# A fused MoE and attention kernel: in the fifth slot of each step the value products ahead of the transposes

## The chip, the cores and the metric

The kernel runs on one core of one Trainium2 chip. The metric is the time of one execution on the device in microseconds (us): the median of three runs before the change is 196.93 us (196.74 to 197.12). A profile is one further execution, with times of every instruction.

## What is computed

`x` is (2, 512, 128): two batches of 512 tokens. The reference adds two blocks to it, one after the other:

```python
x = x + moe(x, cond, ...)          # 8 experts, 2 taken per token, and a shared one
xn = layernorm(x, g_in)
q = (xn @ Wq) * 64 ** -0.5         # 16 heads of 64
k, v = xn @ Wkv                    # one key and one value head for all, and a null key and value ahead
sim = q @ k.T + bias               # causal, and masked by mask_BxS
attn = softmax(sim)
out = (attn @ v) @ Wo
x = x + layernorm(out, g_out)
```

The change touches the attention alone, where most of the time is spent: scores, softmax, the product with the values, the projection.

## The kernel before

The program is written engine by engine (one block each for SyncE, GpSimd, ScalarE, VectorE and TensorE), with semaphores between them. An engine works through its instructions in the order written, and an instruction that waits holds all that stand behind it on that engine. So the order in the text is the schedule.

The attention is a loop over 8 pairs of heads `p` and over 2 batches `b`: 16 steps, numbered here n = 2p + b from 0 to 15, so that even steps are batch 0 and odd steps batch 1. One more round, `p == PAIRS`, drains the pipeline. Only the lower triangle of the 512 x 512 scores is made. Each step has five slots `i` = 0 to 4 (`SLOTS`). In slot `i`

- TensorE makes the scores of the slot's units (`UNITS`; 512 columns in all, in one or two units, each of two matmuls: high part with `q_both` and `k_hi`, rest with `q_one` and `k_lo`) in one of two banks (`S_BANK`), `scores`, L1119;
- VectorE adds the bias, takes the row's minimum into `neg_max` and writes `neg_s` (`score_slot`, L830; the profile shows L844);
- ScalarE takes the exponentials into `probs` with the row sums (`exp_slot`, L599; L607). `probs` has the name `hidden` in the rows, since it lies in that buffer.

The probabilities are turned by TensorE in blocks of 128 x 128, four to a slot (`transposes`, L1134; L1141), into one of two banks (`T_BANK`), and copied from there to `probsT` (`evacuate`, L253) by ScalarE (L267) or VectorE (L269), by turns: `(b + i) % 2 == 0` is ScalarE's. The transposes run `LAG` = 4 slots behind the scores: slot 4 turns block 0 of its own step, slots 0 to 3 turn blocks 1 to 4 of the step before. So block 0 of an even step is ScalarE's to copy, block 0 of an odd step VectorE's. Block `k` of a step can be turned when block `k` - 2, which used the same bank, has been copied (the wait in L1138), and blocks 2 to 4 want all exponentials of their step.

`weigh_values` (L1148) multiplies the five copied blocks of the step before with the values: sixteen matmuls in three pieces, once a step in slot 4. Its weights are 64 columns wide (`128*64` in the rows), all the others 128. Each piece waits for the copies it reads; the last one (`PIECES`) for that of block 4, which was turned in slot 3. VectorE then normalises the result with the inverse sums (`normalise`, L869; L876) in slot 1 of the next step, and TensorE projects it in slot 3 (`project`, L1209). The queries of the next step are made in slot 2, split by ScalarE (L571) and VectorE (L779) in slot 3.

TensorE's order in slot 4 before the change: scores, transposes of block 0, value products. Behind them come slot 0's scores of the next step and the transposes of block 1. ScalarE's in slot 4: the copy of block 0 (even steps), then the slot's exponentials. VectorE's in slot 4: the minimum of the scores, then the copy of block 0 (odd steps).

In the drain round nothing is scored. TensorE turns the last step's blocks 1 and 2, projects step 14, turns blocks 3 and 4 and the inverse sums, and then makes the last value products and the last projection. VectorE's order there: the copy of step 15's block 0 (still slot 4 of step 15), `normalise` of step 14 (L932), the copy of block 2, the inverse sums and the closing norm.

```python
if done and (done[1] + done[2]) % 2 == 0:      # ScalarE, L638
    evacuate(act, *done)
if p < PAIRS:
    exp_slot(p, b, i)
```

Of the kernel before, what the change touches and what calls it, by code (L numbers as in the profile page):

```python
# [5 lines left out]
def moe_then_attention_program(nc, x, cond, score_bias, keep_mask, wt, wg, w_gate, w_up, w_down,  # L6
# [21 lines left out]
    PAIRS = H // 2  # L28
# [15 lines left out]
    SLOTS = len(UNITS)  # L44
# [11 lines left out]
    PIECES = [([0], (0, 2)), ([1, 3], (1, 3)), ([2], (4,))]  # L56
# [4 lines left out]
    with ctx:  # L61
# [163 lines left out]
        def back(p, b, steps):  # L225

            q, c = p - (steps + 1 - b) // 2, (b + steps) % 2
            return None if not 0 <= q < PAIRS else (q, c)
# [7 lines left out]
        def following(p, b):  # L236

            q, c = (p, 1) if b == 0 else (p + 1, 0)
            return (q, c) if q < PAIRS else None

        def ordinal(p, b):
            return B * p + b

        def any_step(p, b, least):

            return ordinal(p, b) >= least
# [6 lines left out]
        def evacuate(engine, p, b, i):  # L253

            n = ordinal(p, b)
            engine.wait_ge(t_ps, SLOTS * n + i + 1)
            if i < 2 and any_step(p, b, 2):
                engine.wait_ge(pv_ps, len(PIECES) * n - len(PIECES))
            par = (b + i) % 2
            if i == SLOTS - 1:  # L260
                to = probsT[:, b, :, at_j[2]:at_j[2] + 2 * P]
                src = T_BANK[par][:].rearrange("p (h c) -> p h c", h=2)
            else:
                to = probsT[:, b, i // 2, (i % 2) * S:(i % 2 + 1) * S]
                src = T_BANK[par][:]
            if par == 0:
                nc.scalar.activation(to, src, ACT.Copy).then_inc(evac_a, 1)  # L267
            else:
                nc.vector.tensor_copy(to, src).then_inc(evac_v, 1)  # L269
# [239 lines left out]
        def _(act):  # L509
# [55 lines left out]
            def queries_hi(p, b, psum):  # L565
                act.wait_ge(q_ps[b], p + 1)
                if p > 0:
                    act.wait_ge(s_ps, SLOTS * ordinal(p - 1, b) + SLOTS)
                for h in range(2):
                    own = slice(h * D, (h + 1) * D)  # L570
                    nc.scalar.activation(q_both[h][own, half(b)], psum[own, :], ACT.Copy, scale=float(D) ** -0.5).then_inc(qhi_ok[b], 1)  # L571
# [27 lines left out]
            def exp_slot(p, b, i):  # L599

                n = ordinal(p, b)
                for at, (h, t, off) in enumerate(UNITS[i]):
                    w = (t + 1) * P
                    act.wait_ge(neg_ok, NU * n + before[i] + at + 1)
                    if i == 0 and any_step(p, b, 2):
                        act.wait_ge(t_ps, SLOTS * n - SLOTS)
                    nc.scalar.activation(probs[:, b, h, at_t[t]:at_t[t] + w], neg_s[:, (b + i) % 2, off:off + w], ACT.Exp,  # L607
                                         bias=neg_max[:, b, h * QT + t:h * QT + t + 1], scale=-1.0,
                                         accum_out=row_sum[:, b, h * QT + t:h * QT + t + 1]).then_inc(exp_ok, 1)

            def inverse_copied(p, b):

                act.wait_ge(wide_ps, b + 1)
                act.wait_ge(head_ok, ordinal(p, b) - 1)
                nc.scalar.activation(inv_wide[:, b, :], X_BANK[:], ACT.Copy).then_inc(wide_ok, 1)

            def null_weight(p, b):

                act.wait_ge(gap_ok, ordinal(p, b) + 1)
                nc.scalar.activation(null_exp[:, b, :], null_gap[:, b, :], ACT.Exp).then_inc(nexp_ok, 1)  # L620

            def body(p, par, j):
                for b in range(B):
                    for i in range(SLOTS):
                        last, two = back(p, b, 1), back(p, b, 2)
                        if two == (PAIRS - 1, B - 1) and i == 0:
                            inverse_copied(*two)
                        if (p, b, i) == (PAIRS - 1, B - 1, SLOTS - 1):
                            inverse_copied(*last)
                        if p == PAIRS and last and i == 0:  # L630
                            null_weight(*last)
                        if i == 3 and p < PAIRS and following(p, b):
                            queries_hi(*following(p, b), X_BANK)
                        if (p, b) == (0, 0):
                            if i == 2:
                                keys_hi(1, bank[2])
                        done = lagged(p, b, i, LAG)
                        if done and (done[1] + done[2]) % 2 == 0:  # L638
                            evacuate(act, *done)
                        if p < PAIRS:  # L640
                            exp_slot(p, b, i)
                        if p < PAIRS and last and i == 0:
                            null_weight(*last)

# [306 lines left out]
        def _(pe):  # L951
# [196 lines left out]
            def weigh_values(p, b, piece):  # L1148

                n = ordinal(p, b)  # L1150
                tiles_k, banks = PIECES[piece]
                for i in banks:
                    evacuated(pe, p, b, i)
                if piece == 0 and any_step(p, b, 1):
                    pe.wait_ge(head_ok, n)
                for k in tiles_k:
                    w = (QT - k) * P
                    for h in range(2):
                        last = mm(PV_BANK[h * D:(h + 1) * D, k * P:S], v_sb[:, b * QT + k, :],
                                  probsT[:, b, h, at_j[k]:at_j[k] + w], k == 0, k == 2, loose=True)  # L1160
                last.then_inc(pv_ps, 1)
# [59 lines left out]
            def second_batch(i):  # L1221

                if i == 2:
                    pe.wait_ge(xnTl_ok, 2)
                    pe.wait_ge(v_ok, 1)
                    pe.wait_ge(negnull_ok, 1)
                    keys(1, bank[2])
                    values_made(1, bank[4])
                if i == 3:
                    pe.wait_ge(qlo_ok[0], 2)  # L1230
                    pe.wait_ge(qone_ok[0], 2)
                    queries(0, 1, 0, X_BANK)
                    pe.wait_ge(kl_ok, B)

            def body(p, par, j):
                for b in range(B):
                    for i in range(SLOTS):
                        one, two = back(p, b, 1), back(p, b, 2)
                        if (p, b, i) == (0, 1, 0):
                            null_value(1)  # L1240
                        if p < PAIRS:
                            scores(p, b, i)
                        done = lagged(p, b, i, LAG)
                        drain = p == PAIRS
                        if i == 3 and two and not drain:
                            project(*two)
                        if (p, b) == (0, 0):
                            second_batch(i)
                        if done:
                            transposes(*done)  # L1250
                        if drain and (b, i) == (0, 3):
                            inverse_wide(1)
                        if (p, b, i) == (PAIRS - 1, B - 1, 3):
                            inverse_wide(0)
                        if i == SLOTS - 1 and one and not drain:
                            for piece in range(len(PIECES)):
                                weigh_values(*one, piece)
                        if drain and (b, i) == (0, 1):
                            project(*two)
                        if drain and (b, i) == (0, 4):  # L1260
                            weigh_last(0)
                            weigh_last(1)
                            project_last()
                        if i == 2 and p < PAIRS and following(p, b) and (p, b) != (0, 0):
                            q, c = following(p, b)
                            pe.wait_ge(wq_split, q + 1)
                            pe.wait_ge(*((qlo_ok[0], 2 * q + 2) if c == 1 else (qlo_ok[1], 2 * q)))
                            queries(q, c, q % 2, X_BANK)
                        if p == 0 and b == 1:
                            if i == 4:  # L1270

                                pe.wait_ge(v_ok, B)
                                pe.wait_ge(negnull_ok, B)
# [26 lines left out]
```

## Time and profile before

| what | us |
|---|---|
| median of three runs | 196.93 |
| the profiled execution | 197.6 |
| its span, first to last instruction | 195.9 |
| TensorE matmuls busy | 186.3 |
| TensorE weight loads busy | 145.5 |
| VectorE busy | 163.1 |
| ScalarE busy | 139.2 |
| GpSimd busy | 69.8 |

The attention loop takes the span from about 45 to 183 us; a step is about 8.8 us. The profiled execution took 197.6 us, of which 195.9 lie between its first and its last instruction. PE stands for matmuls on TensorE, PEld for its weight loads, DVE for VectorE, ACT for ScalarE. Records of matmuls overlap, since the next one enters before the last has left; start to start is what one costs.

### The profile page before, as it was taken

How to read it: one execution, taken by the hardware profiler on the slowest of the kernel's cores; microseconds unless marked ns; L12 is line 12 of the kernel's file. 1: busy time of each engine (PE TensorE's matmuls, PEld its weight loads, DVE VectorE, ACT ScalarE, POOL GpSimd, SP SyncE). 2: the span in 40 equal slices, each digit the busy share in tenths (PEclk: the TensorE clock that was granted, in tenths of full speed). 3: DMA queues.
4: the chain of work that ended last, by engine and by line, in shares of the span. 5: the costliest groups of instructions: out<-in, count | busy, mean ns of one | idle time of the engine just before them, and what ended most of it. 6: DMA issues, size and time to landing. Idle time of an engine off the chain costs nothing.

```text
span 195.9 us, 4183 instructions
## 1 busy us (share of the span) xinstructions
PE 186.3 (95%) x1263; PEld 145.5 (74%) x1264; DVE 163.1 (83%) x489; ACT 139.2 (71%) x386; POOL 69.8 (36%) x168
## 2 busy tenths in 40 slices
PE   7999999999999999999999999999999999998980
PEld 2688789869669696876878696868778696967750
DVE  6668677788999798979897897989898898987685
ACT  2724533458998787968787887879697977978440
POOL 7362895200460352216123503522161333021243
PEclk9999999999999999999999999999999999999997
DMA  4849900000028203710650273055117401010003
GB/s 143 227 105 288 323 21 0 0 5 0 0 59 247 83 3 85 243 54 21 170 192 5 62 241 83 3 129 204 54 50 210 125 2 58 3 55 3 0 0 109
DMA packets 20244, 17.95 MB, mean 92 GB/s; under 512 B 5877, under 2 KB 16254, under 8 KB 20222
## 3 DMA queue, kind: packets, MB, share of 16 engines
q1 hardware_dynamic: 19422, 17.29, 30.4%
q10 hardware_dynamic: 800, 0.39, 0.7%
q8 instruction: 10, 0.16, 0.3%
q14 instruction: 12, 0.10, 0.2%
HBM read 16.93 MB, written 0.75 MB: 90 GB/s over the span
## 4 chain that ended last, share of the span: by engine, by line
PE 79%; DVE 10%; DMA 3%; issue 3%; ACT 2%; POOL 0%; DVEq 0%; SPq 0%
PE bank L953 62%; PE bank L1141 15%; DMA inv_dram<-inv_rows 2%; DVE neg_s L844 2%; DMA inv_wide<-inv_dram 2%; DVE xn L894 1%; ACT hidden L607 1%; DVE headsT L876 1%; DVE probsT L269 1%; ACT q_both L571 1%; PE bank L973 1%; PE bank L1077 1%; DVE stats L882 1%; PE bank L1206 0%; DVE q_both L779 0%
## 5 line engine op out<-in xcount | busy, mean ns | idle before, releaser
L607 ACT ACTIVATE hidden<-neg_s,neg_max 128x512 f32<-128x512 f32 (+3 forms) x128 | 70.9, 555 | 17.5 <-DVE neg_max L844 15.4
L844 DVE CUSTOM_DVE_ANT_0 neg_s<-bank,bias_sb,neg_null_now 128x512 f32<-128x512 f32 (+3 forms) x128 | 65.7, 547 | 12.3 <-PE bank L953 11.8
L1141 PE MATMUL bank<-ident,hidden 128*128 128x128 f32 x320 | 48.5, 275 | 0.1
L953 PE MATMUL bank<-k_hi,q_both 128*128 128x512 f32 (+3 forms) x128 | 45.2, 359 | 1.5 <-DVE neg_max L844 1.2
L1141 PEld LDWEIGHTS bank<-ident,hidden 128*128 128x128 f32 x320 | 36.5, 141 | 2.6 <-issue 0.4
L953 PE MATMUL bank<-probsT,v_sb 128*64 128x256 f32 (+3 forms) x264 | 38.0, 431 | 0.0
L953 PE MATMUL bank<-k_lo,q_one 65*128 65x512 f32 (+3 forms) x128 | 37.5, 323 | 0.0
L953 PEld LDWEIGHTS bank<-k_hi,q_both 128*128 128x128 f32 x128 | 24.2, 189 | 11.0 <-issue 5.4
L267 ACT ACTIVATE probsT<-bank 128x512 f32<-128x512 f32 x40 | 23.6, 589 | 8.7 <-PE bank L1141 8.4
L953 PEld LDWEIGHTS bank<-probsT,v_sb 128*64 128x64 f32 x264 | 16.4, 136 | 17.2 <-issue 15.4
L269 DVE COPY probsT<-bank 128x512 f32<-128x512 f32 x40 | 27.5, 687 | 1.4 <-PE bank L1141 0.6
L480 POOL CAST q_one<-q_both 64x512 fp32r<-64x512 f32 x30 | 18.2, 607 | 26.7 <-ACT q_both L571 24.2
L953 PEld LDWEIGHTS bank<-k_lo,q_one 65*128 65x128 f32 x128 | 24.4, 190 | 0.5
L607 ACT ACTIVATION_READ_ACCUMULATOR hidden<-neg_s,neg_max 128x1 f32 x128 | 24.0, 188 | 0.0
L779 DVE SCALAR_TENSOR_TENSOR q_both<-bank,q_both 64x512 fp32r<-64x512 f32 x32 | 22.0, 688 | 1.3 <-ACT q_both L571 0.4
L571 ACT ACTIVATE q_both<-bank 64x512 fp32r<-64x512 f32 x32 | 18.7, 585 | 2.7 <-PE bank L953 2.3
L953 PEld LDWEIGHTS bank<-wo_sb,headsT 128*128 128x128 f32 x128 | 16.7, 191 | 1.5 <-DVE xn L894 0.3
L953 PE MATMUL bank<-wo_sb,headsT 128*128 128x128 f32 x128 | 17.0, 276 | 0.0
L465 POOL TENSOR_TENSOR full_sum<-row_sum,null_exp 128x8 f32<-128x8 f32 x16 | 3.2, 200 | 34.2 <-ACT null_exp L620 34.2
L388 POOL TENSOR_SCALAR_AFFINE_SELECT bias_sb<-bias_sb 128x256 f32<-128x256 f32 x32 | 11.9, 407 | 1.0 <-DVE inv_sum L853 1.0
L876 DVE TENSOR_TENSOR headsT<-bank,inv_wide 128x512 f32<-128x512 f32 x15 | 10.3, 686 | 1.7 <-PE bank L953 1.3
L458 POOL TENSOR_TENSOR null_gap<-neg_max,neg_null_now 128x8 f32<-128x8 f32 x16 | 3.2, 202 | 22.0 <-DVE neg_max L844 22.0
(156 smaller groups left out, 242.4 us busy)
## 6 DMA issues: line engine op xcount, KB each, us to landing
bias_sb<-fside_16xSxS_dram SPq DMA_DIRECT2D x8, 512.0 KB, 5.9
inv_wide<-inv_dram SPq DMA_DIRECT2D x28, 128.0 KB, 2.9
bias_sb<-fside_16xSxS_dram SPq DMA_DIRECT2D x8, 384.0 KB, 4.6
bias_sb<-fside_16xSxS_dram SPq DMA_DIRECT2D x8, 256.0 KB, 4.1
bias_sb<-fside_16xSxS_dram SPq DMA_DIRECT2D x8, 128.0 KB, 2.6
wq_sb<-L_cond_Wq_dram SPq DMA_DIRECT2D x1, 512.0 KB, 3.5
wo_sb<-L_cond_Wo_dram SPq DMA_DIRECT2D x1, 512.0 KB, 9.1
out_dram<-x_sb SPq DMA_DIRECT2D x3, 128.0 KB, 1.8
```

The lines of the kernel that those rows point to most:

```text
L267: nc.scalar.activation(to, src, ACT.Copy).then_inc(evac_a, 1)
L269: nc.vector.tensor_copy(to, src).then_inc(evac_v, 1)
L388: pool.affine_select(out=diagonal, in_=diagonal, compare_op=ALU.is_ge, fill=NEG, base=0, pattern=[[0, 2], [-1, P]], channel_multiplier=1). ...
L458: pool.tensor_tensor(null_gap[:, b, :], neg_max[:, b, :], neg_null_now[:, b, :], ALU.subtract).then_inc(gap_ok, 1)
L480: pool.tensor_copy(q_one[h][0:D, half(b)], q_both[h][h * D:(h + 1) * D, half(b)].bitcast(f32)).then_inc(qone_ok[b], 1)
L571: nc.scalar.activation(q_both[h][own, half(b)], psum[own, :], ACT.Copy, scale=float(D) ** -0.5).then_inc(qhi_ok[b], 1)
L607: nc.scalar.activation(probs[:, b, h, at_t[t]:at_t[t] + w], neg_s[:, (b + i) % 2, off:off + w], ACT.Exp, bias=neg_max[:, b, h * QT + t:h * ...
L779: nc.vector.scalar_tensor_tensor(out=q_both[h][other, half(b)], in0=psum[own, :], scalar=float(D) ** -0.5, in1=q_both[h][own, half(b)].bit ...
L844: nc.vector.tensor_tensor_reduce(out=neg_s[:, (b + i) % 2, off:off + w], in0=S_BANK[(b + i) % 2][:, off:off + w], in1=bias_sb[:, par, h, a ...
L876: nc.vector.tensor_tensor(headsT[:, half(b)], PV_BANK[:], inv_wide[:, b, :], ALU.mult).then_inc(head_ok, 1)
L953: return nc.tensor.matmul(o, a, b, start=start, stop=stop, skip_group_check=loose)
L1141: last = nc.tensor.transpose(T_BANK[(b + i) % 2][:, cols(c)], probs[:, b, h, at:at + P], ident[:])
```

## The change

Two edits. On TensorE, in slot 4, `weigh_values` of the step before now stands directly behind the scores, and the transposes of the step's own block 0 behind it. The drain round is left as it was; so is slot 4 of step 0, which has no value products. On ScalarE, in slot 4 of every step in the loop, the exponentials now stand ahead of the copy of block 0. This has an effect in even steps, step 0 among them, since in odd steps VectorE copies block 0. VectorE's order is unchanged. No instruction is added or removed.

```diff
@@ -635,10 +635,13 @@
                         done = lagged(p, b, i, LAG)
-                        if done and (done[1] + done[2]) % 2 == 0:
+                        behind = i == SLOTS - 1 and p < PAIRS
+                        if done and (done[1] + done[2]) % 2 == 0 and not behind:
                             evacuate(act, *done)
                         if p < PAIRS:
                             exp_slot(p, b, i)
+                        if done and (done[1] + done[2]) % 2 == 0 and behind:
+                            evacuate(act, *done)
@@ -1246,15 +1249,15 @@
                             second_batch(i)
+                        if i == SLOTS - 1 and one and not drain:
+                            for piece in range(len(PIECES)):
+                                weigh_values(*one, piece)
                         if done:
                             transposes(*done)
                         if drain and (b, i) == (0, 3):
                             inverse_wide(1)
                         if (p, b, i) == (PAIRS - 1, B - 1, 3):
                             inverse_wide(0)
-                        if i == SLOTS - 1 and one and not drain:
-                            for piece in range(len(PIECES)):
-                                weigh_values(*one, piece)
```

## Rows read from the trace of the kernel before

**Rows 1.** The page: the chain that ended last, shares of the span by engine.

```profile
PE 79%; DVE 10%; DMA 3%; issue 3%; ACT 2%; POOL 0%; DVEq 0%; SPq 0%
```

**Rows 2.** The waits: engine, tile, line, releaser; us in total, times, longest.

```profile
DVE probsT L269 <- PE bank L1141: 0.6, 2, 0.3
```

**Rows 3.** The timeline of PE, step 7's slot 4 onward: start, length, line, tiles, count.

```profile
108.95 0.28 PE L953 MATMUL bank<-k_lo,q_one 65*128 65x128 f32 x1
109.06 0.62 PE L1141 MATMUL bank<-ident,hidden 128*128 128x128 f32 x4
109.61 2.37 PE L953 MATMUL bank<-probsT,v_sb 128*64 128x512 f32 x16
...
112.25 0.40 PE L953 MATMUL bank<-k_lo,q_one 65*128 65x512 f32 x1
112.48 0.60 PE L1141 MATMUL bank<-ident,hidden 128*128 128x128 f32 x4
112.84 0.42 PE L953 MATMUL bank<-k_hi,q_both 128*128 128x384 f32 x1
113.10 0.34 PE L953 MATMUL bank<-k_lo,q_one 65*128 65x384 f32 x1
...
113.83 0.37 PE L953 MATMUL bank<-k_hi,q_both 128*128 128x256 f32 x1
```

**Rows 4.** The timeline of PEld, both sides of the value products; idle before in brackets.

```profile
109.61 0.20 PEld L953 LDWEIGHTS bank<-probsT,v_sb 128*64 128x64 f32 x4 [0.17 <-issue]
...
111.91 0.19 PEld L953 LDWEIGHTS bank<-k_hi,q_both 128*128 128x128 f32 x1 [0.39 <-issue]
```

**Rows 5.** The timeline of PE, step 15's slot 4 and the drain round.

```profile
180.86 2.37 PE L953 MATMUL bank<-probsT,v_sb 128*64 128x512 f32 x16
183.16 1.09 PE L1141 MATMUL bank<-ident,hidden 128*128 128x128 f32 x8
184.09 1.09 PE L953 MATMUL bank<-wo_sb,headsT 128*128 128x128 f32 x8
185.02 1.04 PE L1141 MATMUL bank<-ident,hidden 128*128 128x128 f32 x8
185.89 0.60 PE L1206 MATMUL bank<-ident,inv_rep 128*128 128x128 f32 x4
```

**Rows 6.** The timeline of DVE, step 7's slot 4 and step 8's slot 0.

```profile
111.39 0.68 DVE L269 COPY probsT<-bank 128x512 f32<-128x512 f32 x1
112.68 0.75 DVE L844 CUSTOM_DVE_ANT_0 neg_s<-bank,bias_sb,neg_null_now 128x512 f32<-128x512 f32 x1 [0.60 <-PE bank L953]
```

**Rows 7.** The timelines of ACT and PE: steps 7 and 8, slots 3 and 4; block 2's transposes.

```profile
109.68 0.60 ACT L267 ACTIVATE probsT<-bank 128x512 f32<-128x512 f32 x1
...
119.39 0.60 ACT L267 ACTIVATE probsT<-bank 128x512 f32<-128x512 f32 x1
...
120.95 0.39 ACT L607 ACTIVATE hidden<-neg_s,neg_max 128x128 f32<-128x128 f32 x1
...
122.24 0.62 PE L1141 MATMUL bank<-ident,hidden 128*128 128x128 f32 x4
```

**Rows 8.** The timelines of ACT and PEld, step 0's slot 4 and behind it.

```profile
50.24 0.60 ACT L267 ACTIVATE probsT<-bank 128x512 f32<-128x512 f32 x1
...
51.89 0.71 ACT L607 ACTIVATE hidden<-neg_s,neg_max 128x512 f32<-128x512 f32 x1
52.03 0.42 PEld L1141 LDWEIGHTS bank<-ident,hidden 128*128 128x128 f32 x4 [0.20 <-ACT hidden L607]
```

**Rows 9.** The timeline of DVE, step 15's slot 4 and the drain round.

```profile
181.31 0.69 DVE L269 COPY probsT<-bank 128x512 f32<-128x512 f32 x1
183.28 0.69 DVE L876 TENSOR_TENSOR headsT<-bank,inv_wide 128x512 f32<-128x512 f32 x1 [1.28 <-PE bank L953]
184.29 0.69 DVE L269 COPY probsT<-bank 128x512 f32<-128x512 f32 x1 [0.32 <-PE bank L1141]
184.90 0.19 DVE L853 RECIPROCAL inv_sum<-full_sum 128x8 f32<-128x8 f32 x1
```

## The prediction

> **What bounds the kernel now.** I read the chain that ended last first: 79% of the span is PE [rows 1], and the page has PE busy for 186.3 of 195.9 us. Then the timeline of PE over a step: in steps 1 to 14 one matmul follows the other with hardly a wait between them. So the loop's pace is TensorE's, and a step costs the distance from one stretch of value products to the next, on average (180.86 - 109.61) / 8 = 8.9 us [rows 3, 5]. VectorE waits for TensorE, not it for VectorE: 0.60 us for step 8's first scores [rows 6]. So two questions decide. What does the new order save on TensorE in a step? And where does the later copy of block 0 hold somebody who has no time to spare?
>
> **TensorE in the middle of a step.** The number of matmuls stays, and with it the 16 value products (109.61 to 111.91, 2.30 us [rows 3, 4]). What can change are the two joints, where the weights change between 128 columns and 64. The weight loads show that there nothing is loaded ahead: PEld is idle for 0.17 us on the way in and 0.39 us on the way out [rows 4]. The first load on the far side starts 0.07 us before the recorded end of the last matmul on the near side, whichever kind it is: transposes end at 109.06 + 0.62 = 109.68, the load is at 109.61; value products end at 111.98, the load is at 111.91 [rows 3, 4]; in the drain they end at 183.23, and transposes follow at 183.16 [rows 5].
>
> The way in: the last score matmul ends at 108.95 + 0.28 = 109.23 [rows 3]. By the same 0.07 the value products start at 109.16, which is 0.45 us before 109.61.
>
> The way out: before, from the first load of the scores at 111.91 to the transposes of block 1 at 112.48 there are 0.57 us [rows 3, 4]. After, the transposes come first. Four of them cost 0.36 us (112.48 to 112.84 [rows 3]), and behind value products 0.06 more: in the drain eight take 0.93 us there (183.16 to 184.09) and 0.87 elsewhere (185.02 to 185.89) [rows 5]. Then the scores behind transposes: the high part of 384 columns takes 0.26 us (112.84 to 113.10), 512 columns are 0.06 more (records of 0.34 and 0.40), the rest takes 0.23 (112.25 to 112.48) [rows 3]. Sum 0.42 + 0.55 = 0.97, against 0.57: 0.40 us later.
>
> So a step gains 0.45 - 0.40 = 0.05 us; with the rounding of eight rows 0.05 to 0.08, and I take 0.065. Steps 1 to 14 make 14 x 0.065 = **0.91 us gained**. No joint from scores into value products is in the trace, so the way in is bounded: the record of 0.28 us for 128 columns holds some 0.06 us in which the matmul waited for its own weights; if the joint counts from there, the gain is about 0.12 us a step (1.7 us); if this joint is dearer than the others by what I count as gained, it is nothing.
>
> The Trainium skill, "TensorEngine Tiling (Array Packing)", Key Properties, speaks against the edit: a change of tiling mode drains the engine, and there are two such changes a step in either order. The rows agree that both joints are exposed. By that rule alone the step gains nothing, and the sum below would lack its first term.
>
> **The copy of block 0 in odd steps (VectorE).** Its place in VectorE's queue is unchanged, but its transposes now end later. In step 7 VectorE is free at 111.39 and copies at once [rows 6]. After, the transposes start at 109.16 + 2.30 = 111.46, their last record ends at 111.46 + 0.06 + 0.60 = 112.12, and the copy starts near 112.15, 0.76 us late. Behind it stands slot 0's bias and minimum. It waits today until 112.68 for its scores; it would start at 112.15 + 0.61 = 112.76. The scores of slot 2, at 113.83, need its result, today at 112.68 + 0.75 = 113.43 [rows 3, 6]. Of the 0.40 us between, the 0.08 and the 0.065 are used: no TensorE stall, cost nothing. If that cover went, each 0.1 us over it would cost 0.1 in seven steps.
>
> **The copy of block 0 in even steps (ScalarE).** Left ahead of the exponentials it would block them, so it moves behind. The last exponential of step 8's fifth slot starts at 120.95 and is 0.39 long: the copy runs from 121.34 to 121.94, where today it is at 119.39. Block 2's transposes, in the same bank, start at 122.24 [rows 7]. With 0.1 us for the signal and the load there are about 0.2 us, less the 0.065: covered, cost nothing. Of all covers in the loop this is the thinnest. Exponentials of the next slot 0 start after 122.2 anyway.
>
> **Step 0 has no such cover.** There is no value product there, so nothing is gained, but the copy is still moved. Today ScalarE copies at 50.24 in its wait for VectorE, and block 2's transposes load at 52.03, released by an exponential [rows 8]. After, the copy takes the place of the instruction at 51.89 and ends at 52.49; with 0.05 us for the signal the load is at 52.53: **0.5 us lost**, and TensorE, busy from there on, doesn't regain it.
>
> **The end has no cover either.** In step 15 VectorE copies block 0 at 181.31, long before anybody needs it [rows 9]. After, value products start 0.45 us earlier, the transposes at 182.70, and their last record ends at 183.36. VectorE, which is strictly in order, copies from 183.40 to 184.09, and only then normalises step 14, from 184.00 to 184.69 (the instruction behind a copy starts 0.61 us after it, as 184.90 after 184.29); today that runs from 183.28 to 183.97 [rows 9]. The projection of step 14, today at 184.09 [rows 5], waits for it. Block 2's transposes wait for the copy too, to 184.14, and are done by 184.65. So the projection is late by 184.69 - 183.97 = **0.72 us**. Behind it TensorE goes on without a pause to the last value products, and the end is a chain from there. I take all 0.72; if the later work had slack, it would be less, down to perhaps 0.4.
>
> **Sum.** -0.91 + 0.5 + 0.72 = +0.3 us. The profiled execution took 197.6 us, 195.9 of span and 1.7 around it; it would become 197.9. It lies 0.67 above the median of 196.93, and I put the same difference on the median: **197.2 us**.
>
> **Rivals.** *The joint is better than I count* (0.12 us a step): -1.7 + 1.2 = -0.5, 196.4 us. For it: the record of the last score matmul holds a wait of its own. Against it: three joints in the rows fit the recorded end. *The joint saves nothing*: +1.2 us, 198.1. For it: the count of joints is unchanged, and this kind of joint isn't in the trace. Against it: all that are there cost the same. *ScalarE's copy becomes the bound*, slower: the place is block 2's transposes in the seven even steps 2 to 14. The slack is 0.13 us; from there each 0.1 us that the exponentials of the fifth slot slip costs 0.7 us in all; slipping by the 0.08 us that VectorE starts later, it is still within; by 0.25 us the time would be 198.0. *It doesn't do what it says*: the third piece of the value products waits for the copy of block 4, and an earlier start would only wait there. That piece is the last 256 of 1280 columns, so it comes some 1.8 us after the start, at about 110.9; in step 7 ScalarE makes that copy from 109.68 to 110.28 [rows 7]. So no; if it waited at the start, the step would lose what it gains, as in the second rival.
>
> **How the numbers follow.** The forecast (196.8 to 197.6) has 0.5, the better joint 0.18, the joint that saves nothing 0.2, the copy as the bound with its kin 0.12. The range reaches from 196.4 to 198.1. About 0.2% (0.4 us) is what a measurement can tell from no change: faster than 196.54 holds 0.18; within, to 197.32, the greater part of the forecast, 0.44; slower 0.38.
>
> **What would show it.** Right: in step 7 value products start 0.2 us after the last score matmul instead of 0.66; the distance from stretch to stretch falls by some 0.065 us; VectorE's waits for transposes (0.6 us in 2 now [rows 2]) become some 7 us in 8; block 2's transposes of step 0 wait about 0.7 us, for ScalarE's copy; in the drain PE pauses for about half a us ahead of block 2's transposes. Wrong: waits of PE for ScalarE's copies in even steps; a step that is as long as before; a drain that is not longer.

## The result, and the profile after

| | before | after |
|---|---|---|
| median, 20 runs each | 197.12 us | 197.66 us |
| after to before | | 1.0029, 95% interval 1.0016 to 1.0043 |
| the profiled execution | 197.6 us | 197.58 us |
| its span | 195.9 us | 195.9 us |

The changed kernel is slower by 0.29%, or 0.57 us (0.32 to 0.85). The two profiled executions don't show this: they take the same time. The one of before is slow for its kernel. It holds one wait of VectorE for a transfer, in step 5, which the profile after hasn't got:

```profile
DVE headsT L876 <- DMA inv_wide<-inv_dram: 0.4, 1, 0.4
```

In that step (91.94 from 82.60) the distance between two stretches of value products is 9.34 us, in step 9 it is 9.00, in the other odd steps from 3 to 13 it is 8.87 or 8.88, in the even ones 8.79 or 8.80. The longer steps 5 and 9 are 0.6 us that the executions of the other kernels below don't have, so step is compared with step here, not span with span.

**The joints.** PE in step 7 of the changed kernel, from the last score matmul of slot 4 to the transposes of block 1 (start, length, line, tiles, count):

```profile
108.88 0.27 PE L956 MATMUL bank<-k_lo,q_one 65*128 65x128 f32 x1
109.08 2.37 PE L956 MATMUL bank<-probsT,v_sb 128*64 128x512 f32 x16
111.39 0.66 PE L1144 MATMUL bank<-ident,hidden 128*128 128x128 f32 x4
111.80 0.48 PE L956 MATMUL bank<-k_hi,q_both 128*128 128x512 f32 x1
112.11 0.40 PE L956 MATMUL bank<-k_lo,q_one 65*128 65x512 f32 x1
112.35 0.60 PE L1144 MATMUL bank<-ident,hidden 128*128 128x128 f32 x4
```

Against [rows 3]: from the last score matmul to the value products 0.20 us, where it was 0.66. From the end of the stretch (111.39) to block 1's transposes 0.96, where it was 0.57. From the last score matmul to block 1's transposes that is 3.47 us instead of 3.53. The next stretch but one starts 17.53 us after this one:

```profile
126.61 2.37 PE L956 MATMUL bank<-probsT,v_sb 128*64 128x512 f32 x16
```

**VectorE** waits for the transposes in odd steps, as the waits say (engine, tile, line, releaser: us in total, times, longest) and the timeline around step 7's slot 4:

```profile
DVE probsT L269 <- PE bank L1144: 6.8, 9, 2.0
```

```profile
112.08 0.69 DVE L269 COPY probsT<-bank 128x512 f32<-128x512 f32 x1 [0.68 <-PE bank L1144]
112.69 0.74 DVE L847 CUSTOM_DVE_ANT_0 neg_s<-bank,bias_sb,neg_null_now 128x512 f32<-128x512 f32 x1
```

The total was 0.6 us in 2 waits [rows 2]. The scores' minimum, which waited 0.60 us for TensorE [rows 6], now follows the copy without a wait: the wait has changed its place, and no step has become longer by it.

**Step 0.** ScalarE and PE behind the fifth slot of step 0, in the order of time:

```profile
51.60 0.39 ACT L607 ACTIVATE hidden<-neg_s,neg_max 128x128 f32<-128x128 f32 x1
...
52.11 0.60 ACT L267 ACTIVATE probsT<-bank 128x512 f32<-128x512 f32 x1
```

```profile
51.80 0.27 PE L956 MATMUL bank<-k_lo,q_one 65*128 65x128 f32 x1
52.85 0.63 PE L1144 MATMUL bank<-ident,hidden 128*128 128x128 f32 x4 [0.78 <-ACT probsT L267]
```

Block 2's transposes wait 0.78 us for the copy that ends at 52.71. It stands in the place where [rows 8] have an exponential. From the last score matmul to these transposes it is 1.05 us; in the kernel before it is 0.34:

```profile
51.70 0.27 PE L953 MATMUL bank<-k_lo,q_one 65*128 65x128 f32 x1
52.04 0.66 PE L1141 MATMUL bank<-ident,hidden 128*128 128x128 f32 x4
```

**The end.** PE, then VectorE, in step 15's slot 4 and the drain round:

```profile
179.65 2.37 PE L956 MATMUL bank<-probsT,v_sb 128*64 128x512 f32 x16
181.95 1.09 PE L1144 MATMUL bank<-ident,hidden 128*128 128x128 f32 x8
183.49 0.63 PE L1144 MATMUL bank<-ident,hidden 128*128 128x128 f32 x4 [0.44 <-DVE probsT L269]
183.99 1.16 PE L956 MATMUL bank<-wo_sb,headsT 128*128 128x128 f32 x8
184.99 1.04 PE L1144 MATMUL bank<-ident,hidden 128*128 128x128 f32 x8
```

```profile
182.65 0.69 DVE L269 COPY probsT<-bank 128x512 f32<-128x512 f32 x1 [1.99 <-PE bank L1144]
183.26 0.68 DVE L879 TENSOR_TENSOR headsT<-bank,inv_wide 128x512 f32<-128x512 f32 x1
```

From the value products to the start of the projection's record it is 4.34 us, where it was 3.23 [rows 5]. The end of the normalisation, which the projection waits for, has moved further: it comes 4.29 us after the value products (183.26 + 0.68), where it was 3.11 [rows 5, 9], 1.18 later. The projection's record starts sooner behind it (0.05 us for 0.12) and is longer by as much (1.16 for 1.09), so the 1.18 is there again at the transposes of blocks 3 and 4: 5.34 us after the value products, where it was 4.16 [rows 5]. 0.46 of the 1.18 is the earlier start of the value products, which leaves 0.72 lost.

### The profile page after: what moved, and what is told of

It reads as the page before. It is cut to its first block, busy times and chain, and to the rows that moved or that the text cites. A ratio compares the mean times of both kernels' runs of the same rounds, so it can differ in the third digit from the quotient of the medians.

```text
span 195.9 us, 4184 instructions
## 1 busy us (share of the span) xinstructions
PE 185.8 (95%) x1264; PEld 146.4 (75%) x1264; DVE 163.1 (83%) x489; ACT 139.3 (71%) x386; POOL 70.3 (36%) x168
## 4 chain that ended last, share of the span: by engine, by line
PE 85%; DVE 9%; ACT 2%; issue 2%; POOL 0%; DVEq 0%
PE bank L956 64%; PE bank L1144 18%; DVE xn L897 1%; ACT hidden L607 1%; DVE neg_s L847 1%; PE bank L976 1%; DVE probsT L269 1%; ACT q_both L571 1%; PE bank L1080 1%; DVE stats L885 1%; PE bank L1209 0%; DVE q_both L782 0%; DVE xnT_lo L790 0%; DVE hidden L697 0%; POOL rstd L394 0%
## 5 line engine op out<-in xcount | busy, mean ns | idle before, releaser
L1144 PE MATMUL bank<-ident,hidden 128*128 128x128 f32 x320 | 49.0, 276 | 1.2 <-ACT probsT L267 0.8
L956 PE MATMUL bank<-k_hi,q_both 128*128 128x512 f32 (+3 forms) x128 | 44.6, 354 | 1.2 <-DVE neg_max L847 0.9
L530 ACT ACTIVATE leaky<-bank 128x512 f32<-128x512 f32 x10 | 6.0, 597 | 7.2 <-PE bank L956 7.2
```

Of the source, the lines that this page charges most:

```text
L530: nc.scalar.activation(leaky[:, s % 2, :], GATE_BANK[s % 2][:], ACT.Prelu, alpha=SLOPE).then_inc(leaky_ok, 1)
L956: return nc.tensor.matmul(o, a, b, start=start, stop=stop, skip_group_check=loose)
L1144: last = nc.tensor.transpose(T_BANK[(b + i) % 2][:, cols(c)], probs[:, b, h, at:at + P], ident[:])
```

## Experiments

All ratios are to the kernel before, run on the same chip.

**ScalarE's edit alone.**

```diff
-                        if done and (done[1] + done[2]) % 2 == 0:
+                        behind = i == SLOTS - 1 and p < PAIRS
+                        if done and (done[1] + done[2]) % 2 == 0 and not behind:
                             evacuate(act, *done)
                         if p < PAIRS:
                             exp_slot(p, b, i)
+                        if done and (done[1] + done[2]) % 2 == 0 and behind:
+                            evacuate(act, *done)
```

> Only ScalarE's edit: in every step's fifth slot the exponentials ahead of the copy of block 0; TensorE's order as before. Theory A (the ends cost, the middle gains): step 0's block-2 transposes wait for the copy, about 0.67 us as in the changed kernel; in even steps 2 to 14 the copy ends near 122.05 on the clock of the kernel before, ahead of the transposes at 122.24, so nothing more is lost, and nothing gained: +0.67 us, ratio 1.0034. Theory B (what costs in the changed kernel is ScalarE's later copy in every even step): a wait of TensorE in seven more steps, +1 us or more, ratio 1.005 and up.

Measured: 197.54 us, 1.0036 (1.0019 to 1.0053). PE of this kernel behind step 0's fifth slot, and three stretches of value products in the middle:

```profile
51.44 0.27 PE L956 MATMUL bank<-k_lo,q_one 65*128 65x128 f32 x1
52.49 0.63 PE L1144 MATMUL bank<-ident,hidden 128*128 128x128 f32 x4 [0.78 <-ACT probsT L267]
...
109.57 2.37 PE L956 MATMUL bank<-probsT,v_sb 128*64 128x512 f32 x16
118.37 2.37 PE L956 MATMUL bank<-probsT,v_sb 128*64 128x512 f32 x16
127.24 2.37 PE L956 MATMUL bank<-probsT,v_sb 128*64 128x512 f32 x16
```

The same wait of 0.78 us stands at step 0, and steps in the middle take 8.80 and 8.87 us, by turns, as they do in the kernel before. So the edit costs where there are no value products to cover it, and only there. The time alone would leave room for theory B, whose 1.005 lies in the interval; the length of the steps refutes it.

**ScalarE's edit in step 0 alone.** The line that goes is that of ScalarE's edit alone.

```diff
-                        behind = i == SLOTS - 1 and p < PAIRS
+                        behind = i == SLOTS - 1 and p < PAIRS and p == 0
```

> The kernel before, with ScalarE's edit in step 0's fifth slot alone. Theory A: +0.67 us, ratio 1.0034, the wait of block 2's transposes in step 1 for ScalarE's copy, with all later steps as before. Theory B (the loop takes the delay up again): ratio 1.000.

Measured: 197.40 us, 1.0029 (1.0015 to 1.0044). The wait is the same:

```profile
52.86 0.63 PE L1144 MATMUL bank<-ident,hidden 128*128 128x128 f32 x4 [0.78 <-ACT probsT L267]
```

Nothing later takes it up: from these transposes to step 1's value products it is 4.07 us, in the kernel before 4.10, the steps behind are as long as before, and the interval excludes no change.

**TensorE's edit in step 15 alone.** ScalarE's order is that of before.

```diff
+                        early = (p, b) == (PAIRS - 1, B - 1)
+                        if i == SLOTS - 1 and one and not drain and early:
+                            for piece in range(len(PIECES)):
+                                weigh_values(*one, piece)
                         if done:
                             transposes(*done)
...
-                        if i == SLOTS - 1 and one and not drain:
+                        if i == SLOTS - 1 and one and not drain and not early:
```

> The kernel before, with TensorE's edit in step 15's fifth slot alone. Theory A: the distance from that slot's scores to the last projection grows from 9.17 to 9.88 us: +0.71 us, ratio 1.0036; VectorE's copy of block 0 waits about 2 us, and step 14's normalisation stands behind it. Theory B (the drain has slack for it): ratio 1.000 to 1.001.

Measured: 197.30 us, 1.0022 (1.0006 to 1.0037). The interval holds the 0.36% expected, just, and excludes no change; it also reaches into theory B's 1.000 to 1.001, so the trace has to decide. PE and VectorE in this kernel's drain:

```profile
179.21 2.37 PE L956 MATMUL bank<-probsT,v_sb 128*64 128x512 f32 x16
181.51 1.09 PE L1144 MATMUL bank<-ident,hidden 128*128 128x128 f32 x8
182.20 0.69 DVE L269 COPY probsT<-bank 128x512 f32<-128x512 f32 x1 [1.99 <-PE bank L1144]
182.81 0.68 DVE L879 TENSOR_TENSOR headsT<-bank,inv_wide 128x512 f32<-128x512 f32 x1
183.04 0.63 PE L1144 MATMUL bank<-ident,hidden 128*128 128x128 f32 x4 [0.44 <-DVE probsT L269]
```

Counted from the value products, it is the drain of the changed kernel to within 0.01 us. The last projection starts at 188.38 here, 9.17 us after the value products, in the changed kernel also 9.17, before 7.99: 1.18 later, of which the earlier start takes back 0.46. So 0.72 us are lost, and theory B falls.

**Both ends left alone: the edits in the middle.** Step 0 keeps ScalarE's order of before, step 15 TensorE's. Of the diff only the two conditions are shown; they are used as in the experiments above.

```diff
+                        behind = i == SLOTS - 1 and p < PAIRS and p > 0
...
+                        early = (p, b) != (PAIRS - 1, B - 1)
```

> Both edits, but step 0 keeps ScalarE's old order and step 15 keeps TensorE's old order. Theory A: the two costs at the ends (0.67 and 0.71 us) are gone, the gain in steps 1 to 14 stays (about 0.07 us a step, 0.98 in all): -1.0 us, ratio 0.995, faster than both kernels. Theory B (the joints save nothing that reaches the end; the loop's gain in the trace is made of two DMA waits that the kernel before happened to have): ratio 0.999 to 1.001.

Measured: 195.98 us, 0.9951 (0.9936 to 0.9967). This beats both kernels; before it was 197.07 in the same runs. Three stretches and the end:

```profile
107.78 2.37 PE L956 MATMUL bank<-probsT,v_sb 128*64 128x512 f32 x16
116.53 2.37 PE L956 MATMUL bank<-probsT,v_sb 128*64 128x512 f32 x16
125.34 2.37 PE L956 MATMUL bank<-probsT,v_sb 128*64 128x512 f32 x16
...
178.91 2.37 PE L956 MATMUL bank<-probsT,v_sb 128*64 128x512 f32 x16
182.14 1.09 PE L956 MATMUL bank<-wo_sb,headsT 128*128 128x128 f32 x8
```

Two steps take 17.56 us where ScalarE's edit alone has 17.67, and from the value products to the projection it is 3.23 us again. The gain of the joints reaches the end; theory B falls. The -1.0 us is a little more than the 0.91 that the steps of the changed kernel give; the interval is 0.65 to 1.26.

**TensorE's edit alone.** ScalarE still copies ahead of the exponentials.

```diff
+                        if i == SLOTS - 1 and one and not drain:
+                            for piece in range(len(PIECES)):
+                                weigh_values(*one, piece)
                         if done:
                             transposes(*done)
...
-                        if i == SLOTS - 1 and one and not drain:
-                            for piece in range(len(PIECES)):
-                                weigh_values(*one, piece)
```

> Only TensorE's edit; ScalarE still copies block 0 ahead of the fifth slot's exponentials. Theory A: in even steps the copy now waits for the later transposes (their last record ends near 120.8 on the clock of the changed kernel's step 8) and holds the exponentials by about 1.1 us; block 2's transposes, which want these, wait some 0.4 us in seven steps, about 2.5 us; less 0.98 for the joints, plus 0.71 at the end: +2.2 us, ratio 1.011. Theory B (ScalarE has the time; its edit only costs step 0): -0.3 us, ratio 0.999.

Measured: 198.48 us, 1.0082 (1.0057 to 1.0106). ScalarE and PE around the end of step 8:

```profile
121.14 0.60 ACT L267 ACTIVATE probsT<-bank 128x512 f32<-128x512 f32 x1 [1.44 <-PE bank L1144]
121.64 0.60 ACT L607 ACTIVATE hidden<-neg_s,neg_max 128x384 f32<-128x384 f32 x1
...
121.76 0.42 PE L956 MATMUL bank<-k_hi,q_both 128*128 128x384 f32 x1
122.77 0.66 PE L1144 MATMUL bank<-ident,hidden 128*128 128x128 f32 x4 [0.23 <-ACT hidden L607]
```

ScalarE waits 1.44 us for the transposes, and block 2's transposes then wait for its exponentials: from the first scores of that slot, at 121.76, to the transposes it is 1.01 us, where it is 0.61 without the wait. The mechanism is that of theory A; the size was less, 1.6 us (1.1 to 2.1) for 2.2. The trace has two reasons. The six odd steps 3 to 13 take 9.15 us each, where the changed kernel's take 8.81: 0.34 lost for a wait of 0.40, which the next experiment explains. And step 15 takes 9.25 us, in the changed kernel 9.24, so it loses nothing: slot 3's scores wait there for VectorE anyway, and start 0.67 us after the transposes ahead of them, in the changed kernel 1.07. Six steps pay, not seven. Six times 0.34, less 0.91 and plus 0.72, is 1.85 us, inside the interval.

**ScalarE's copy between the two exponentials.** As the kernel with both ends left alone, and in even steps from 2 on the copy stands between the exponentials of the fifth slot. The lines that go are that kernel's.

```diff
+                    if between and at == 0:
+                        evacuate(act, *between)
...
-                            exp_slot(p, b, i)
-                        if done and (done[1] + done[2]) % 2 == 0 and behind:
-                            evacuate(act, *done)
+                            exp_slot(p, b, i, done if behind and (done[1] + done[2]) % 2 == 0 else None)
```

> The kernel with both ends left alone, and in even steps ScalarE's copy between the two exponentials of the fifth slot, not behind both. It removes the 0.03 us by which block 2's transposes wait for the copy in seven steps. Theory A (these odd steps are paced by VectorE, whose minimum the scores of slot 3 wait for, so the 0.03 us comes back there): the wait in slot 1 goes, the one in slot 3 grows from 0.04 to about 0.08, time as without this edit, ratio to the kernel before 0.995. Theory B (each wait of TensorE counts): 0.2 us less than that, ratio 0.994, and a step shorter by 0.03 us in the trace.

Measured: 196.05 us, 0.9956 (0.9935 to 0.9976), as without it. PE of step 9, in the kernel with both ends left alone, and then with the copy between, there with the weight load of slot 3's scores (PEld) and its wait:

```profile
120.65 0.27 PE L956 MATMUL bank<-k_lo,q_one 65*128 65x128 f32 x1
120.80 0.63 PE L1144 MATMUL bank<-ident,hidden 128*128 128x128 f32 x4
...
122.89 0.43 PE L956 MATMUL bank<-k_hi,q_both 128*128 128x512 f32 x1
...
123.39 1.06 PE L956 MATMUL bank<-wo_sb,headsT 128*128 128x128 f32 x8
```

```profile
121.07 0.28 PE L956 MATMUL bank<-k_lo,q_one 65*128 65x128 f32 x1
121.18 0.62 PE L1144 MATMUL bank<-ident,hidden 128*128 128x128 f32 x4
...
123.23 0.19 PEld L956 LDWEIGHTS bank<-k_hi,q_both 128*128 128x128 f32 x1 [0.24 <-DVE neg_max L847]
123.26 0.48 PE L956 MATMUL bank<-k_hi,q_both 128*128 128x512 f32 x1
...
123.81 1.05 PE L956 MATMUL bank<-wo_sb,headsT 128*128 128x128 f32 x8
```

In slot 1 block 2's transposes come 0.15 us after the last score matmul with the copy behind, and 0.11 with it between. In slot 3 the scores take 0.50 us (122.89 to 123.39) and 0.55 (123.26 to 123.81): what is saved in slot 1 is waited for in slot 3. In step 8 of the kernel with both ends left alone, an even step, slot 3's scores take 0.46. So these odd steps are paced by VectorE, whose minimum slot 3's scores want, and TensorE has some 0.09 us in each to spare (0.55 - 0.46). Theory A holds, and it also says why the waits of 0.40 us in the experiment before cost only 0.34 a step: part of each falls into time that TensorE would have waited anyway.

## Why the prediction was right

**The way in, 0.45 us earlier.** Right: 0.46. The value products start 0.07 us before the recorded end of the last score matmul (108.88 + 0.27 = 109.15), as at the three joints that were in the rows. The other end, 0.12 us a step, is out.

**The way out, 0.40 us later.** Right: 0.96 - 0.57 = 0.39. So a step gains 0.46 - 0.39 = 0.07 us. Over two steps it is 17.67 - 17.53 = 0.14 (from 109.08 to 126.61 in the changed kernel). From step 1's value products to step 14's it is 113.95 us, where ScalarE's edit alone has 114.80: 0.85 over thirteen steps, so 0.91 over fourteen, the sum forecast.

The rows say where it comes from. Going in, four transposes in front of the value products take 0.55 us where four between scores take 0.36 [rows 3], so that joint costs 0.19; the last score matmul in front of them takes 0.20, and 0.11 in front of transposes [rows 3], so this one costs 0.09. Going out, transposes behind the value products take 0.41 (111.39 to 111.80) for 0.36, 0.05 more; scores' first matmul took 0.34 there (111.91 to 112.25 [rows 3, 4]) and takes 0.31 behind transposes (111.80 to 112.11), 0.03 more. That is 0.22 us before and 0.14 after, 0.07 but for the rounding.

The Trainium skill's rule on tiling modes ("TensorEngine Tiling (Array Packing)", Key Properties) is borne out in that both joints are still exposed: the first weight load behind each starts with its matmul, at 109.08 and 111.38, not ahead of it. But it does not follow that the order is indifferent: what stands on either side of the drain is worth 0.065 us a step.

**The copy on VectorE, at no cost.** Right. It was to start 2.99 us after the value products (112.15 - 109.16) and the minimum 3.60 after; in the profile it is 3.00 and 3.61, and no step is longer for it.

**The copy on ScalarE in even steps, at no cost.** Right in the sum, wrong in the slack. The copy starts 0.50 us after the last exponential, not 0.39, in step 8 as in the others:

```profile
120.83 0.39 ACT L607 ACTIVATE hidden<-neg_s,neg_max 128x128 f32<-128x128 f32 x1
121.12 0.18 ACT L607 ACTIVATION_READ_ACCUMULATOR hidden<-neg_s,neg_max 128x1 f32 x1
121.33 0.60 ACT L267 ACTIVATE probsT<-bank 128x512 f32<-128x512 f32 x1
```

This takes the 0.13 us of slack, and block 2's transposes are late by 0.03 us in seven steps. It costs nothing because VectorE's pace in the same steps leaves TensorE 0.09 to spare. The prediction did not name this cover, and with the one that it counted used up, it was lucky here. Its sentence that VectorE waits for TensorE, "not it for VectorE", does not hold in slot 3 of odd steps: its scores take 0.54 us in step 9 of ScalarE's edit alone and 0.46 in step 8, and that is the difference between steps of 8.87 and of 8.80.

**Step 0, 0.5 us.** The mechanism was right, the term mis-sized: 0.70 (from the last score matmul to the transposes 1.05 us for 0.34; in the trace of ScalarE's edit alone 1.57 for 0.86 from the slot's first scores to the transposes). 0.12 of the difference is that later start of the copy, most of the rest a longer way from the copy's end to the load of the transposes' weights (52.71 to 52.82). The 0.05 reckoned for it is what the kernel before has there behind an exponential's read-out (51.98 to 52.03).

**The end, 0.72 us.** Right, by the path forecast: 0.72 in the trace of the changed kernel and of step 15 alone. Nothing behind it had slack. The range down to 0.4 was not needed.

**The sum.** -0.91 + 0.70 + 0.72 = 0.51 us, against +0.3 forecast and 0.57 (0.32 to 0.85) measured. The direction and the parts are the forecast's, but the size was low: +0.3 lies just under the interval, 197.66 just above the band of 196.8 to 197.6 that was given the chance of 0.5, and no change had a larger chance (0.44) than slower (0.38). The 0.2 us missed at step 0 carries the result over the 0.2% that was counted as no change. Of the rivals, the better joint and the joint that saves nothing are refuted by the distances, ScalarE's copy as the bound by its edit alone, and that the value products would wait for block 4's copy by their third piece, which runs without a wait.

## What to carry to other kernels

A software pipeline has a middle and two ends, and a reordering is paid for separately in each. Here the middle of the loop gains 0.9 us and the ends lose 1.4; with the edit kept away from the first and the last step the same change makes the kernel 0.5% faster. Before an operation is moved behind another, look for the step in which that other is absent (the first) and for the one in which what waits for it is in a hurry (the last).

An engine that is busy throughout can still be paced by another in some steps: a wait that one removes there comes back at the next place where the two meet, as the 0.04 us in slot 1 did in slot 3.

## What the runs showed of the hardware

Behind an exponential that sums its row, ScalarE's next copy starts now 0.39 us, now 0.50 after it. In the changed kernel's slot 1 of step 8 it starts while the sum is read out:

```profile
115.22 0.39 ACT L607 ACTIVATE hidden<-neg_s,neg_max 128x128 f32<-128x128 f32 x1
115.52 0.19 ACT L607 ACTIVATION_READ_ACCUMULATOR hidden<-neg_s,neg_max 128x1 f32 x1
115.61 0.57 ACT L267 ACTIVATE probsT<-bank 128x512 f32<-128x512 f32 x1
```

In the fifth slot, with instructions of the same kinds and sizes, it starts when the read-out is over (121.12 + 0.18 = 121.30, and 121.33). All eight even steps show the 0.50 in the fifth slot. From step 2 on, that copy waits for one semaphore more than the other (that of earlier value products, in `evacuate`); step 0's copy does not and starts 0.50 after too, so this is not the reason. What makes the difference was not tried and stays open.
